# Products for the softmax maxima: two query tiles at a time in four PSUM banks

## The edit

From the second pair on, one call computes the products of two query tiles for both heads: four products, into the two banks of `ps_z`, one bank of `ps_o` and bank 1 of `ps_m`. It does so at steps 5 and 17 of a pair, where before there were four single calls at steps 2, 8, 17 and 23. VectorE reduces the two single banks one by one and `ps_z` in one instruction. The V projection moves from step 10 to 13, the transposition of the maxima from 18 to 11, and VectorE's order is changed to suit; the DMAs that stack the low part of Q go behind that of the maxima.

```diff
--- before.py
+++ after.py
@@ -26,13 +26,13 @@
 WARM_AGAIN = 3
 
 
-PE_AT = dict(proj_k=2, proj_q=8, proj_v=10, turn_max=18, turn_o=17, prep=23, wo=23)
-
-MAX_AT = {0: (1, 2), 2: (1, 3), 5: (2, 0), 7: (2, 1)}
-ACT_AT = dict(gate_row=0, hi_k=1, w_hi=0, hi_q=6, v_hi=8, o_hi=12, rexp=1, ln=3, ln_hi=0)
-DVE_AT = dict(acc=0, rden0=4, lo_k=2, norm0=7, lo_q=8, v=10, rden1=9, norm1=9, row=13, o_lo=13, gates0=2,
-              gates1=3, gates2=4, gates3=10, gates4=11, x1=0, stats0=1, stats1=2, stats2=6, ln=0,
-              ln_lo=0, diff=0, bias=0, gate_lo=2)
+PE_AT = dict(proj_k=2, proj_q=8, proj_v=13, turn_max=11, turn_o=17, prep=23, wo=23)
+
+MAX_AT = {1: (1, 2), 5: (2, 0)}
+ACT_AT = dict(gate_row=0, hi_k=1, w_hi=0, hi_q=6, v_hi=10, o_hi=12, rexp=1, ln=3, ln_hi=0)
+DVE_AT = dict(acc=0, rden0=0, lo_k=2, norm0=0, max1=(3, 3, 3), lo_q=8, row=9, rden1=9, norm1=9, v=10,
+              max2=(12, 14, 14), o_lo=13, gates0=2, gates1=3, gates2=4, gates3=10, gates4=11, x1=0, stats0=1,
+              stats1=2, stats2=6, ln=0, ln_lo=0, diff=0, bias=0, gate_lo=2)
 
 PE_FIRST = dict(turn_first=1, proj_k=2, proj_q=6, proj_v=10, turn_max=18)
 ACT_FIRST = dict(hi_k=1, w_hi=7, hi_q=3, v_hi=8)
@@ -187,6 +187,16 @@
         def max_steps(x):
             return {s: (x + dx, t) for s, (dx, t) in (FIRST_MAX_AT if x == 0 else MAX_AT).items() if x + dx < X}
 
+
+        def smax_done(x, t=NB - 1):
+            return 4 * (x - 1) + t + 1 if x == 1 or x == 2 and t < 2 else 2 * x + 2 + t // 2
+
+        def max_before(x, t):
+            return 4 * (x - 1) + t if x == 1 or x == 2 and t < 2 else 6 * x - 9 + 3 * (t // 2)
+
+        def max_done(x):
+            return max_before(x + 1, 0)
+
         block = ctx.enter_context(nc.Block())
 
         @block.sync
@@ -236,9 +246,11 @@
                 load_w(k)
             for x in range(X):
                 if x + 2 < X:
-                    stack_in(x + 2, PARTS, (0, 1))
+                    stack_in(x + 2, PARTS[:3], (0, 1))
                 if x + 1 < X:
                     max_row(x + 1)
+                if x + 2 < X:
+                    stack_in(x + 2, PARTS[3:], (0, 1))
                 if x == 0:
                     sp.dma_start(x1T[:, :, :], yT.rearrange("b d n -> d b n")).then_inc(S["x1T_in"], 16)
                     load_y(1)
@@ -397,7 +409,7 @@
                         for h2 in range(2):
                             act.wait_ge(stacked[x % 2][h2], (x // 2 + 1) * STK)
                         if x > 0:
-                            act.wait_ge(S["smax"], x * NB)
+                            act.wait_ge(S["smax"], smax_done(x))
                         hi_part(x + 2, 0)
                     if at == place["hi_q"] and x + 2 < X:
                         hi_part(x + 2, 1)
@@ -524,8 +536,17 @@
 
 
             def row_max(x, t):
-                dve.wait_ge(S["smax"], (x - 1) * NB + t + 1)
+                dve.wait_ge(S["smax"], smax_done(x, t))
                 nc.vector.tensor_reduce(mx[:, x % 2, :, t], ps_z[:, :, :], AX.X, ALU.max).then_inc(S["max_ok"], 1)
+
+            def two_tiles_max(x, t, o_bank, part):
+                dve.wait_ge(S["smax"], smax_done(x, t))
+                if part == 0:
+                    nc.vector.tensor_reduce(mx[:, x % 2, 1, t + 1:t + 2], ps_m[:, 1, :], AX.X, ALU.max).then_inc(S["max_ok"], 1)
+                elif part == 1:
+                    nc.vector.tensor_reduce(mx[:, x % 2, 0, t + 1:t + 2], ps_o[:, o_bank, :], AX.X, ALU.max).then_inc(S["max_ok"], 1)
+                else:
+                    nc.vector.tensor_reduce(mx[:, x % 2, :, t], ps_z[:, :, :], AX.X, ALU.max).then_inc(S["max_ok"], 1)
 
             def max_row(x):
                 dve.wait_ge(S["mT"], x)
@@ -612,28 +633,34 @@
                 place = DVE_AT | DVE_FIRST if x == 0 else DVE_AT
                 for at in range(16):
                     s = at // 2
-                    if at % 2 == 1 and s in max_steps(x):
+                    if x == 0 and at % 2 == 1 and s in max_steps(x):
                         row_max(*max_steps(x)[s])
                     if x == 0 and at in DVE_FIRST_V:
                         v_lo(0, DVE_FIRST_V[at])
+                    if at == place["acc"] and x > 1:
+                        add_wo(x - 2)
                     if at == place["rden0"] and x > 0:
                         normalise(2 * x - 2, 0)
-                    if at == place["acc"] and x > 1:
-                        add_wo(x - 2)
                     if at == place["norm0"] and x > 0:
                         normalise(2 * x - 2, 1)
                     if at == place["lo_k"] and x + 2 < X:
                         lo_part(x + 2, 0)
+                    for part in range(3):
+                        if x > 0 and x + 1 < X and at == place["max1"][part]:
+                            two_tiles_max(x + 1, 2, 0, part)
                     if at == place["lo_q"] and x + 2 < X:
                         lo_part(x + 2, 1)
+                    if at == place["row"] and x + 1 < X:
+                        max_row(x + 1)
+                    if at == place["rden1"] and x > 0:
+                        normalise(2 * x - 1, 0)
+                    if at == place["norm1"] and x > 0:
+                        normalise(2 * x - 1, 1)
                     if at == place["v"] and g + 1 < VG:
                         v_lo(g + 1, x % 4)
-                    if at == place["rden1"] and x > 0:
-                        normalise(2 * x - 1, 0)
-                    if at == place["row"] and x + 1 < X:
-                        max_row(x + 1)
-                    if at == place["norm1"] and x > 0:
-                        normalise(2 * x - 1, 1)
+                    for part in range(3):
+                        if x > 0 and x + 2 < X and at == place["max2"][part]:
+                            two_tiles_max(x + 2, 0, 1, part)
                     if at == place["o_lo"] and x > 0:
                         o_lo(x - 1)
                     if x == BIAS_PAIR + 1 and at == place["bias"]:
@@ -778,8 +805,17 @@
                              start=True, stop=True)
                 ins.then_inc(S["smax"], 1)
 
+            def two_tiles_scores(x, t0, o_bank):
+                for t in (t0, t0 + 1):
+                    for h in range(2):
+                        rows = slice(h * DH, (h + 1) * DH)
+                        bank = ps_z[:, h, :] if t == t0 else ps_o[:, o_bank, :] if h == 0 else ps_m[:, 1, :]
+                        ins = mm(bank, h_stage[rows, x % 2, 1, t * P:(t + 1) * P], h_stage[rows, x % 2, 0, :],
+                                 start=True, stop=True)
+                ins.then_inc(S["smax"], 1)
+
             def turn_maxima(x):
-                pe.wait_ge(S["max_ok"], x * NB)
+                pe.wait_ge(S["max_ok"], max_done(x))
                 tr(ps_m[0:2 * NB, 1, 0:P], mx[:, x % 2, :, :].rearrange("p h t -> p (h t)"), ident[:, :]).then_inc(S["mT"], 1)
 
 
@@ -924,8 +960,29 @@
                         if n == 1 and t == 0:
                             pe.wait_ge(S["max0_ok"], 2 * NB)
                         else:
-                            pe.wait_ge(S["max_ok"], (n - 1) * NB + t)
-                        queries_scores(n, t)
+                            pe.wait_ge(S["max_ok"], max_before(n, t))
+                        if x == 0:
+                            queries_scores(n, t)
+                        elif t == 2:
+                            if x == 1:
+                                pe.wait_ge(S["mrow_ok"], 1)
+                            if x == 4:
+                                pe.wait_ge(S["xT_lo_ok"], 2)
+                            if x == BIAS_PAIR + 1:
+                                pe.wait_ge(S["b_out_ok"], 1)
+                            if x == PAIRS + 2:
+                                pe.wait_ge(S["x1_ok"], 1)
+                            if x == PAIRS + 4:
+                                pe.wait_ge(S["xT_lo_ok"], 3)
+                            if x == PAIRS + 5:
+                                pe.wait_ge(S["diff_ok"], 1)
+                            pe.wait_ge(S["o_ok"], 2 * x - 1)
+                            two_tiles_scores(n, t, 0)
+                        else:
+                            if g + 1 < VG:
+                                pe.wait_ge(S["vlo_ok"], (g + 1) * NB + x % 4 + 1)
+                            pe.wait_ge(S["o_ok"], 2 * x)
+                            two_tiles_scores(n, t, 1)
                     if step == 2 and 2 * x - 1 + h >= 0:
                         e = 2 * x - 1 + h
                         if e == kc == 0:
@@ -933,6 +990,8 @@
                         if kc == 0:
                             if e >= 2:
                                 pe.wait_ge(S["o_ok"], e - 1)
+                            if h == 0 and 1 < x < X - 1:
+                                pe.wait_ge(S["max_ok"], max_before(x + 1, 0) + 2)
                             pe.wait_ge(S["vlo_ok"], (e // 8 + 1) * NB)
                         pe.wait_ge(*p_lo_ready(e, kc))
                         pv_chunk(e, kc)
```

(21 more changed lines are left out.)

## The computation

```python
x = y
n = layernorm(x)
q, k, v = n @ Wq.T + bq, n @ Wk.T + bk, n @ Wv.T + bv      # 16 heads of 64
x = x + softmax(q @ k.T / 8) @ v @ Wo.T + bo
n = layernorm(x)
probs = softmax(n @ router_w.T)                            # 16 experts, the 4 best kept
gate = top4(probs)
x = x + sum_shared(gelu(n @ up.T) @ down.T) + sum_routed((gelu(n @ up.T) * gate) @ down.T)
```

## Where the time went without the edit

| | us |
|---|---|
| median of 3 runs | 255.33 (254.79 to 256.58) |
| profiled execution, own time | 255.91 |
| its span, slowest core | 253.8 |
| spans of the 8 cores | 249.7 to 253.8 |
| PE busy | 230.3 (91%) |
| DVE busy | 192.4 (76%) |
| POOL busy | 171.8 (68%) |
| ACT busy | 147.5 (58%) |

### Its profile

How to read it: one execution, slowest core, us unless ns; L and a number is a source line. 1 busy time by engine, 2 the same in 40 slices (tenths; PEclk the granted TensorE clock), 3 DMA queues, 4 the chain that set the end, 5 groups by cost and what they waited for, 6 DMA issues and landing times.

```text
span 253.8 us, 6168 instructions; the slowest of 8 cores (249.7 to 253.8 us)
## 1 busy us (share of the span) xinstructions
PE 230.3 (91%) x2414; PEld 120.9 (48%) x2414; DVE 192.4 (76%) x362; ACT 147.5 (58%) x253; POOL 171.8 (68%) x172
## 2 busy tenths in 40 slices
PE   8387876999999999999999999999999997889793
PEld 2121323555565655555554556565555674434230
DVE  3368694689888887888887898879799457669695
ACT  2543553667686757666575756676565765248330
POOL 1604157496987878796969978786777982475472
PEclk9777999899999999999999999999999999999999
DMA  6322464634352534433232415242332000000011
GB/s 113 97 62 62 103 178 144 155 90 85 84 106 75 115 77 100 97 86 82 45 79 51 99 30 114 45 92 54 75 83 46 3 0 4 0 3 0 0 41 41
DMA packets 19195, 17.88 MB, mean 70 GB/s; under 512 B 3424, under 2 KB 17376, under 8 KB 19168
## 3 DMA queue, kind: packets, MB, share of 16 engines
q1 hardware_dynamic: 18880, 17.48, 30.2%
q10 hardware_dynamic: 288, 0.02, 0.1%
HBM read 4.35 MB, written 0.52 MB: 19 GB/s over the span
## 4 chain that ended last, share of the span: by engine, by line
PE 66%; DVE 13%; SPq 9%; issue 3%; DMA 3%; ACT 3%; POOL 1%; DVEq 0%; ACTq 0%
PE ps_s L908 9%; PE ps_s L902 9%; SPq L218 8%; PE ps_z L777 6%; PE ps_o L801 5%; PE ps_o L802 5%; PE ps_o L803 5%; PE ps_m L737 5%; PE ps_m L741 3%; PE ps_m L738 3%; PE ps_m L809 3%; DVE a L685 3%; DMA y_tok<-y 2%; DVE mx L538 1%; DMA stack<-mrow 1%
## 5 line engine op out<-in xcount | busy, mean ns | idle before, releaser
L301 POOL TENSOR_TENSOR p_lo<-p 128x512 bf16<-128x512 f32 x126 | 128.9, 1041 | 42.0 <-ACT p L393 41.7
L393 ACT ACTIVATE p<-ps_s 128x512 f32<-128x512 f32 x128 | 76.2, 596 | 40.9 <-PE ps_s L908 38.6
L528 DVE TENSOR_REDUCE mx<-ps_z 128x2 f32<-128x1024 f32 x60 | 73.4, 1223 | 21.3 <-PE ps_z L777 21.0
L801 PE MATMUL ps_o<-vt,p 128*128 128x65 bf16 x512 | 60.4, 194 | 0.2 <-DVE o_sb L554 0.2
L802 PE MATMUL ps_o<-vt,p 128*128 128x64 bf16 x512 | 60.4, 195 | 0.0
L803 PE MATMUL ps_o<-vt,p_lo 128*128 128x65 bf16 x512 | 60.0, 193 | 0.0
L801 PEld LDWEIGHTS ps_o<-vt,p 128*128 128x128 bf16 x512 | 48.7, 98 | 14.6 <-issue 1.6
L802 PEld LDWEIGHTS ps_o<-vt,p 128*128 128x128 bf16 x512 | 48.3, 98 | 12.7 <-issue 0.6
L908 PE MATMUL ps_s<-stack 65*128 65x512 bf16 x128 | 49.0, 383 | 2.9 <-DMA stack<-mrow 2.9
L902 PE MATMUL ps_s<-stack 128*128 128x512 bf16 x128 | 48.9, 382 | 0.0
L803 PEld LDWEIGHTS ps_o<-vt,p_lo 128*128 128x128 bf16 x512 | 48.3, 100 | 0.0
(11 more groups left out here) (153 smaller groups left out, 356.4 us busy)
## 6 DMA issues: line engine op xcount, KB each, us to landing
stack<-h_stage SPq DMA_DIRECT2D x32, 128.0 KB, 2.4
stack<-l_stage SPq DMA_DIRECT2D x64, 64.0 KB, 2.0
stack<-h_stage SPq DMA_DIRECT2D x64, 64.0 KB, 2.0
w<-w SPq DMA_DIRECT2D x12, 256.0 KB, 3.0
y_tok<-y SPq DMA_DIRECT2D x2, 256.0 KB, 4.3
x1T<-yT SPq DMA_DIRECT2D x1, 512.0 KB, 3.7
outT<-o_st SPq DMA_DIRECT2D x4, 128.0 KB, 1.8
stack<-mrow SPq DMA_DIRECT2D x15, 2.0 KB
```

The costliest lines, as they stand in the source:

```text
L301: nc.gpsimd.tensor_tensor(p_lo[:, h, kc, :], p32[:, h, kc, :], p_hi(h, kc), ALU.subtract).then_inc(S["plo_ok"], 1)
L393: act.activation(p32[:, h, kc, :], ps_s[:, s % 2, :], ACT.Exp, scale=SCALE).then_inc(S["exp_ok"], 1)
L528: nc.vector.tensor_reduce(mx[:, x % 2, :, t], ps_z[:, :, :], AX.X, ALU.max).then_inc(S["max_ok"], 1)
L801: mm(d, ph, vh, start=(kc == 0 and t == 0), stop=False, skip_group_check=True)
```

## A guess before measuring

TensorE was taken to bound the stretch. Added waits of 1.85 us, less 0.4 saved and 0.2 of vanishing waits, gave 1.25 us a pair, 14 us over 11 pairs: 269 us, range 257 to 276.

## Measured

The edit cost 7.1% of the run time.

The changed kernel takes 274.03 us (median), against 255.1 us before in the same session: the ratio is 1.071, 95% interval 1.0638 to 1.0781, so it is 7% slower. One of its four runs, 286.57 us, was slow (one die at a lower clock): medians here take in such runs, ratios compare fast runs alone. The profiled execution has a span of 271.5 us on its slowest core, before 253.8.

What follows compares the result with a forecast made beforehand.

Steps and rivals of the forecast that it cites:

- TensorE bounds this stretch, and what it saves is small: Where the change acts, TensorE is busy 79.07 of 80 us; two tiles in one group save 0.2 us, twice a pair.
- The second wait: V projection at step 13, products at step 17 write its bank: hand-over, copy and subtraction against 0.8 us, waiting 0.8 us.
- The first wait: Turning the maxima at step 11 needs all three reductions of step 5's group, about 2.4 us of VectorE; TensorE waits 0.35 us.
- The third wait: Step 17 group's reductions and the output's low part precede the accumulation freeing the next key projection's bank: near 0.7 us.
- 0.2 us a pair of old waits that vanish: Waits in the kernel before that the change removes, subtracted from the added waits: 0.2 us a pair.
- Eleven pairs, the last ones nearly even: The loss falls on the 11 pairs with a V projection, 14 us; first pair unchanged, last ones nearly even.

## Review

### Why the prediction was right, and where its sum was short

The prediction was 269 us, slower, with a range of 257 to 276; the changed kernel took 274.0 us against 255.1. The direction and the mechanism were right. The sum was short, 14 us where the kernel lost 18.9.

**The main cause of the outcome**: bank 1 of `ps_m`, which already carried the V projection and the transposed maxima, was also given a product of the shared group at step 17. To make room, the V projection moved from step 10 to 13 and the transposition from 18 to 11, each to a place where TensorE has too little other work to cover the copies and reductions of the other engines ahead of it or behind it, so TensorE, busy 79 of 80 us before, had to wait for copies and reductions by slower engines and was busy 68 of 80 us. Three kernels show it. With both groups still shared, but the fourth product of the second group kept out of that bank (written over another one, so that one tile's maxima are not its own), 263.1 us; with, besides, the V projection and the transposition in their old places, 253.9 us: the whole loss is gone while the shared groups stay, and with them the product that the group at step 5 puts into that bank. And the kernel before the change, with nothing but the late V projection and the wait for its bank added, took 264.1 us.

**TensorE bounds this stretch, and what it saves is small (0.4 us a pair).** Right in size: a group for two tiles took 0.64 us where two single groups took 0.84, and there are two in a pair. But it bought nothing: with both groups shared and no short hand-overs a pair took 11.63 us on average, against 11.60 before, and an ordinary one (no extra item for any engine) 11.68 against 11.43. That TensorE bounds the whole pair is where this step was too simple. Before the change the key projection already started 0.06 us after the end of VectorE's accumulation of the output projection. The two single groups that were taken away, 0.84 us, stood ahead of that meeting point, and the way to it got only 0.11 us shorter; the two that grew stand behind it, and the way from there got 0.36 us longer.

**The second wait, for the V projection's bank, 0.8 us a pair.** Right: the trace has 6.4 us in 7 waits, 0.9 each. Taking it away shortened the mean pair from 13.11 to 12.24 us, 0.87; adding it to the kernel before lengthened a pair from 11.60 to 12.32, 0.72.

**The first wait, for the transposition of the maxima, 0.35 us a pair.** This is the term that was mis-sized. The profile's wait has that size (2.1 us in 6), but the starts of TensorE's products show 0.44 us lost in an ordinary pair, and the wait is longer in some: with the fourth product kept out of the bank, 0.54 us in the first of the eleven pairs and 0.78 in the one with the layer norm, 0.28 in an ordinary one. Putting the transposition and the V projection back in their old places shortened the mean pair from 12.24 to 11.63 us, 0.61, and an ordinary one by 0.51. That is 0.26 us a pair more than predicted, 2.9 us in eleven pairs. The two were not put back one by one; the V projection started without delay behind the product ahead of it in nine pairs of eleven.

**The third wait, the key projection for the accumulation, 0.7 us a pair.** It is there, 3.7 us in 7, 0.5 each. It stayed when all the loss was gone, and there stood against the 0.4 us that sharing saves. Moving one reduction of 1.2 us behind the accumulation made ordinary pairs 0.5 us shorter (13.1 to 12.6) and left the time at 273.9 us, since others got longer, the one with the layer norm from 13.65 to 15.31. To read VectorE's idle time of 1.17 us in an ordinary pair as room for that reduction in all of them was a mistake.

**0.2 us a pair of old waits that vanish.** The size came out, by luck. TensorE stood idle 0.9 us of 80 before the change, 0.13 a pair, so 0.2 us of waits were not there. What came back instead is that four of the eleven pairs, 11.80 to 12.04 us before, were no longer than the others once the groups were shared and the hand-overs gone (11.67 or 11.68): the extra products of three of them run in time in which the key projection waits for the accumulation anyway. That is why the mean grew by 0.03 us where ordinary pairs grew by 0.25. This term, the third wait and the saving were forecast at 0.1 us a pair together.

**Eleven pairs, the last ones nearly even.** The eleven pairs grew by 16.7 us, where the sum has 13.8 (eleven times 1.25). The last four lost 2.4 us between them, since the transposition's wait is there too (1.8 us in 3); what comes ahead of the eleven got 1.5 us shorter on the profiled core, with the wait of 2.4 us for the maxima's DMA gone, but that part differs between the cores of the kernel before by 4.5 us, so what it owes to the DMA is open. Neither was in the sum, and together they add 1 us with the experts. The last 1.2 us are the difference between the medians (18.9) and the two profiled executions (17.7).

The Trainium skill, "Perfetto Trace Analysis", section Matmul Optimizations, advises: "Ensure all 8 PSUM banks are being leveraged to maximize available instruction-level parallelism." Here the measurement decides the other way for one bank: all eight were in use before the change, this one had an owner at step 17, and with a product put into it there the kernel took 274.0 us, without it 263.1.

### What to carry to other kernels

A buffer that is idle now and then isn't free: before giving it more work, write down for each owner what comes just before and just after, and price the hand-over (last product to first read, copy, subtraction, release) against the work that the bounding engine has in between. Here 1.9 us of hand-over stood against 0.8 us of work, eleven times. And when an engine that is 99% busy is the limit, a saving of 0.2 us on it reaches the end only if the engine that feeds it has slack at the next meeting point: ask for each piece of work on which side of that point it is taken away and on which it is added. Compare the time from one pair to the next and not the busy time, and ordinary pairs apart from the mean.

### What the runs showed of the hardware

- What VectorE releases starts on TensorE after a short or a longer time. From the end of the accumulation (132.89 plus 0.69) to the key projection at 133.62 it is 0.04 us; from the end of the V subtraction (127.74 plus 0.69) to the shared products at 128.69 it is 0.26 (0.25 or 0.26 in all eleven turns). In the kernel before with the late V projection, the same release reached the 64-row products of a single group in 0.14 to 0.15 us, in all eleven turns. The shared group has one more wait in the program behind that for the V bank; that this wait costs the last 0.1 us, and the 64-row products the other 0.1, was not tried.
- Two products of 64 rows, one for each head, started together and took the time of one stream: four of them took 0.54 us to the next work, not four times the 0.21 to 0.22 us between the starts of 128-row products.
- A reduction of 512 columns took 0.68 us and one of 1,024 columns 1.22, and the next instruction on VectorE started 0.60 and 1.14 us after them: two single reductions in place of a joint one cost 0.06 us.
